# The weight blocks of the last turn's experts, on VectorE in place of ScalarE

## What was changed

ScalarE's order:

```diff
             last = TILES - 1
-            blocks(last - 2, 2, 0)
-            blocks(last - 2, 2, 1)
             copy_transposes(last, 0)
             exponential(last, 1)
...
             gelu(last - 2, 3)
-            blocks(last - 2, 3, 0)
             copy_transposes(last, 2)
             exponential(last, 3)
-            blocks(last - 2, 3, 1)
...
             change_tile(last)
-            blocks(last - 1, 0, 0)
-            blocks(last - 1, 0, 1)
             copy_transposes(last, 14)
             exponential(last, 15)
             gelu(last - 1, 1)
-            blocks(last - 1, 1, 0)
-            blocks(last - 1, 1, 1)
...
             gelu(last - 1, 7)
-            blocks(last - 1, 7, 0)
-            blocks(last - 1, 7, 1)
             next_rows(last)
```

VectorE's order:

```diff
             weights(last - 2, 2)
+            blocks_here(20, 25)
+            blocks_here(25, 30)
...
             maximum(last, 3)
             weights(last - 2, 3)
+            blocks_here(30, 35)
+            blocks_here(35, 40)
             next(steps, None)
             next(steps, None)
             next(steps, None)
             dots_half(last - 2, 4, 0)
             maximum(last, 4)
...
             weights(last - 2, 5)
+            blocks_here(50, 55)
+            blocks_here(55, 60)
             maximum(last, 7)
...
             weights(last - 2, 7)
+            blocks_here(70, 75)
+            blocks_here(75, 80)
             maximum(last, 12)
...
             weights(last - 1, 0)
+            blocks_here(0, 5)
+            blocks_here(5, 10)
             maximum(last, 15)
...
             weights(last - 1, 3)
+            blocks_here(30, 35)
+            blocks_here(35, 40)
             next(last_steps, None)
...
             weights(last - 1, 6)
+            blocks_here(60, 65)
+            blocks_here(65, 70)
             next(last_steps, None)
             commit_experts(last, 0)
```

More of the change, by code:

```diff
@@ L612, in _ @@
             exponential(last, 5)
-            blocks(last - 2, 4, 0)
             copy_transposes(last, 5)
             exponential(last, 6)
-            blocks(last - 2, 4, 1)
             gelu(last - 2, 5)
-            blocks(last - 2, 5, 0)
             copy_transposes(last, 6)
             exponential(last, 7)
-            blocks(last - 2, 5, 1)
             copy_transposes(last, 7)
@@ L630, in _ @@
             gelu(last - 2, 6)
-            blocks(last - 2, 6, 0)
             copy_transposes(last, 10)
             exponential(last, 11)
-            blocks(last - 2, 6, 1)
             gelu(last - 2, 7)
@@ L637, in _ @@
             exponential(last, 12)
-            blocks(last - 2, 7, 0)
             next_rows(last - 1)
@@ L641, in _ @@
             exponential(last, 13)
-            blocks(last - 2, 7, 1)
             copy_transposes(last, 13)
@@ L658, in _ @@
             gelu(last - 1, 2)
-            blocks(last - 1, 2, 0)
-            blocks(last - 1, 2, 1)
             expert_scores(last)
             gelu(last - 1, 3)
-            blocks(last - 1, 3, 0)
-            blocks(last - 1, 3, 1)
             gelu(last - 1, 4)
-            blocks(last - 1, 4, 0)
-            blocks(last - 1, 4, 1)
             gelu(last - 1, 5)
-            blocks(last - 1, 5, 0)
-            blocks(last - 1, 5, 1)
             gelu(last - 1, 6)
-            blocks(last - 1, 6, 0)
             softmax_exp(last)
-            blocks(last - 1, 6, 1)
             gelu(last - 1, 7)
-            blocks(last - 1, 7, 0)
-            blocks(last - 1, 7, 1)
             next_rows(last)
@@ L1204, in _ @@
             weights(last - 2, 4)
+            blocks_here(40, 45)
+            blocks_here(45, 50)
             next(steps, None)
@@ L1242, in _ @@
             weights(last - 1, 1)
+            blocks_here(10, 15)
+            blocks_here(15, 20)
             dots_half(last - 1, 2, 0)
```

## What the kernel has to compute

```python
q = (x @ Wq + bq).reshape(B, S, N_HEADS, D_QUERY)          # 8 heads of 64
s1 = jnp.einsum('bshd,nd->bshn', q[..., :32], K1)          # 64 keys each
s2 = jnp.einsum('bshd,nd->bshn', q[..., 32:], K2)
v1, i1 = jax.lax.top_k(s1, 10)
v2, i2 = jax.lax.top_k(s2, 10)
...
vals, best = jax.lax.top_k(all_scores, 10)                 # of the 10 x 10 sums
expert_idx = jnp.take_along_axis(all_indices, best, axis=-1)
scores = jax.nn.softmax(vals, axis=-1)
h = jnp.einsum('bsd,bshkd->bshk', x, W_down[expert_idx])
h = jax.nn.gelu(h, approximate=False) * scores
out = jnp.einsum('bshk,bshkd->bsd', h, W_up[expert_idx])
```

## The kernel as it stood

| | before |
|---|---|
| median of 3 runs | 1444.07 us (1439.72 to 1447.5) |
| the profiled execution | 1441.37 us, its span 1439.6 us |
| TensorE busy | 1216.1 us, 84% |
| VectorE busy | 983.5 us, 68% |
| ScalarE busy | 703.6 us, 49% |
| GpSimd busy | 642.0 us, 45% |
| gathers (L308) | 640, mean 993 ns |
| blocks on ScalarE (L446) | 560, mean 389 ns |
| dot products (L808) | 640, mean 421 ns |

### Its profile

How to read it: one execution, slowest core, us unless ns; L and a number is a source line. 1 busy time by engine, 2 the same in 40 slices (tenths; PEclk the granted TensorE clock), 3 DMA queues, 4 the chain that set the end, 5 groups by cost and what they waited for, 6 DMA issues and landing times.

```text
span 1439.6 us, 23937 instructions
## 1 busy us (share of the span) xinstructions
PE 1216.1 (84%) x7630; PEld 892.3 (62%) x7630; DVE 983.5 (68%) x4037; ACT 703.6 (49%) x1308; POOL 642.0 (45%) x658
## 2 busy tenths in 40 slices
PE   4996898888889999899999999999999888754554
PEld 3552574565567667767776786677667766643443
DVE  5653232446876997698769877986997697478454
ACT  1223123433444776477647755764686476723100
POOL 1000000000054657465646545654666465777775
PEclk9998998998999999999999999999999999987777
DMA  9102010000054656455646545654665465766775
GB/s 353 52 22 99 0 48 1 1 5 15 1 147 129 184 162 216 134 172 153 191 139 171 154 145 167 180 158 134 182 168 159 131 177 150 205 198 190 203 203 171
DMA packets 68289, 196.89 MB, mean 137 GB/s; under 512 B 12273, under 2 KB 23889, under 8 KB 67538
## 3 DMA queue, kind: packets, MB, share of 16 engines
q0 software_dynamic: 51536, 169.06, 40.9%
q1 hardware_dynamic: 15362, 22.23, 4.4%
q10 hardware_dynamic: 1280, 4.20, 1.2%
HBM read 189.15 MB, written 2.10 MB: 133 GB/s over the span
## 4 chain that ended last, share of the span: by engine, by line
PE 52%; DVE 23%; ACT 10%; issue 5%; DMA 4%; POOL 3%; DVEq 2%; SPq 0%; POOLq 0%; ACTq 0%
PE ps L1334 17%; PE ps L1622 9%; PE ps L1363 6%; PE ps L1582 6%; DVE nmx L968 5%; DVE region L808 5%; ACT T L483 4%; PE ps L1357 3%; DMA region<-in_table,experts 3%; PE ps L1604 3%; POOL region L308 3%; DVE T L1010 2%; ACT L483 2%; DVE topi L1018 2%; ACT T L489 2%
## 5 line engine op out<-in xcount | busy, mean ns | idle before, releaser
L308 POOL DMA_INDIRECT region<-in_table,experts x640 | 635.5, 993 | 688.9 <-issue 438.7
L1622 PE MATMUL ps<-region 128*128 128x256 f32 x1260 | 317.1, 404 | 74.4 <-DVE region L829 42.8
L1622 PEld LDWEIGHTS ps<-region 128*128 128x128 f32 x1260 | 247.4, 202 | 151.8 <-ACT region L446 53.7
L808 DVE CUSTOM_DVE_ANT_0 region<-region,xc 128x256 f32<-128x256 f32 x640 | 236.4, 421 | 64.9 <-DMA region<-in_table,experts 61.8
L968 DVE TENSOR_REDUCE nmx<-ps 128x1 f32<-128x1024 f32 x128 | 156.4, 1222 | 100.2 <-PE ps L1582 97.1
L489 ACT ACTIVATE T<-ps 128x1024 f32<-128x1024 f32 x128 | 130.2, 1017 | 134.8 <-PE ps L1363 134.7
L1363 PE MATMUL ps<-ident,T 128*128 128x128 f32 x1088 | 149.8, 283 | 39.2 <-ACT T L483 38.4
L446 ACT ACTIVATE region<-ident,hdot 128x128 f32<-128x128 f32 x560 | 173.3, 389 | 15.7 <-DVE hdot L818 15.7
L1363 PEld LDWEIGHTS ps<-ident,T 128*128 128x128 f32 x1088 | 120.9, 144 | 96.2 <-ACT T L483 58.0
L483 ACT ACTIVATE T<-ps,nmx 128x1024 f32<-128x1024 f32 x128 | 142.4, 1112 | 67.0 <-DVE nmx L968 65.8
L1582 PE MATMUL ps<-kT,T 64*128 64x512 f32 x256 | 147.7, 657 | 27.4 <-ACT T L483 18.3
(11 more groups left out here) (203 smaller groups left out, 1608.9 us busy)
## 6 DMA issues: line engine op xcount, KB each, us to landing
region<-in_table,experts POOLq DMA_INDIRECT x640, 3.7
qT_swap<-T ACTq DMA_DIRECT2D x16, 256.0 KB, 3.4
w2ox<-in_ctx SPq DMA_DIRECT2D x1, 2048.0 KB, 14.2
region<-in_Wff SPq DMA_DIRECT2D x1, 2048.0 KB, 10.8
vecs<-in_vecs POOLq DMA_DIRECT2D x1, 1152.0 KB, 8.0
T<-in_x SPq DMA_DIRECT2D x1, 1024.0 KB, 5.6
region<-in_WkT SPq DMA_DIRECT2D x1, 1024.0 KB, 8.3
T<-in_Wk SPq DMA_DIRECT2D x1, 1024.0 KB, 10.3
```

The costliest lines, as they stand in the source:

```text
L308: pool.indirect_dma_start(rows[:, slot, :], None, a["table"], bass.IndirectOffsetOnAxis(experts[:, g * TOPK + i:g * TOPK + i + 1], 0)).the ...
L808: ins = dve.tensor_tensor_reduce(rows[:, slot, 0:D], rows[:, slot, 0:D], xc[:], 1.0, 0.0, ALU.mult, ALU.add, hdot[:, j:j + 1])
L1622: pe.matmul(expert_sum, rows[:, slot, 0:P], rows[:, slot, D:2 * D], start=False, stop=(j == NE - 1), skip_group_check=True).then_inc(rows_ ...
```

## Timing with the edit

The kernel now needs 1.2% more time.

The kernel with the change takes 1462.03 us (median of 4 runs, 1456.71 to 1465.44) against 1444.78 us before (4 runs): 17.25 us more, a ratio of 1.012 (95% interval 1.0076 to 1.0164). The forecast was 1451 us. The profiled execution has a span of 1458.0 us, 18.4 us more than that of before.

What follows compares the result with a forecast made beforehand. The turn's chain of heads through TensorE, VectorE and ScalarE, then GpSimd's gathers, set the end. 2 us in the turn plus 5.7 us of GpSimd waiting is 7.7, less about 1: 1451 us, 0.5% slower, range 1440 to 1458.

Steps and rivals of the forecast that it cites:

- In the turn, VectorE's added work and ScalarE's relief nearly cancel, and 2 us are lost: Last attention turn: blocks added to VectorE's order nearly cancel against ScalarE's relief; sum 2 us later, an estimate.
- Ten blocks were put at 2.35 us with their drain: Each moved group of ten blocks costs VectorE 2.27 us, about 2.35 with the drain, against ScalarE's 3.03.
- Behind the turn, 9.4 us more before the commit of the last tile's experts, 3.7 us of slack, and so 5.7 us of waiting: Choice of the last tile's experts: four groups add 9.4 us; beyond 3.7 us of slack, GpSimd waits 5.7 us.
- Less about 1 us where blocks are ready sooner for TensorE: Taken off the 7.7 us sum of turn and wait: about 1 us, for blocks ready sooner for TensorE.
- Gathers behind the commit can't win the wait back: The 80 gathers behind GpSimd's wait go at GpSimd's own pace, so they can't recover the 5.7 us.
- The way to the other side: ScalarE bounds the turn: relief brings it 12 us sooner, less 5.7, about 1437 us; faster by over 0.5%: chance 0.12.

## Afterwards

### Why the prediction was wrong

The forecast was 1451 us, 1440 to 1458; the kernel took 1462.03 us. The direction was right, the size was less than half.

**The cause, as measured.** VectorE is the engine that sets the pace in two stretches, and the change puts blocks into both. In the first half of the last attention turn it is busy 90% of the time (45.05 of 50 us from 1150 to 1200) with the maxima, the dot products and the choice of experts. With the turn's blocks alone moved to it the kernel took 1452.45 us against 1442.44 on the same chip, and with only the four groups of the turn's first half moved it took 1452.48 us against 1442.76. While it chooses the last tile's experts it has almost no gaps; with only the blocks behind the turn moved the kernel took 1448.95 us against 1442.44. The rest of the moved blocks are nearly free: with only the two groups behind the turn moved that stand outside that choice, it took 1442.18 us against 1442.76.

**In the turn, VectorE's added work and ScalarE's relief nearly cancel, and 2 us are lost.** This is the step that failed: the turn's term measured 10.0 us. It set VectorE's added work against ScalarE's relief, as if relief were worth something by itself. With the turn's blocks built by neither engine the kernel took 1441.94 us against 1442.44: 24 us less work for ScalarE were worth nothing, and each of the turn's maxima that were compared stood within 0.3 us of its old place. With ScalarE building as before and VectorE doing the same scaling beside it, into a buffer that nobody reads, it took 1455.92 us: VectorE's time alone is enough for the loss. Whether relief gives some of it back once VectorE is late, at most the 3.5 us between this run and 1452.45, stays open. Waits of ScalarE for VectorE's weights had been read as time that would come back. But where ScalarE had waited 3.27 us for the weights of a group, it waited 4.97 us for TensorE once the group's blocks were gone, and the copy behind started when it always did. ScalarE's blocks do stand in the chain of waits before (2.95 us of it at 1241.25), which was no proof either: behind a piece of the chain another wait can end at the same time.

**The cost per block and where it falls in the turn.** Ten blocks were put at 2.35 us with their drain. Four groups stand between the maxima of the first and the ninth head, 9.4 us; the delay from one to the other is 5.9 us in the full change and 6.3 us with the first half's groups alone, as VectorE had gaps there. The largest, 1.79 us, took the first group almost whole: it moved the next maximum by 0.45 us. The prediction named the blocks ahead of the maxima and the full first half, and only the belief in the cancelling kept this delay out of its sum.

**The clock, left out of the sum.** Between the maxima of the tenth and the eleventh head (numbers 9 and 10) the full change loses 2.7 us in which VectorE got no more to do. Behind a pause of TensorE of 2.82 us its granted clock fell from 1.00 to 0.50 (2.4 to 1.2 GHz) for ten microseconds, and eight transposes took 1.94 us in place of 1.06; such longer work of TensorE makes the whole 2.7 us. In all four kernels in which VectorE does more in the turn's first half the clock fell to 0.50 between 1206 and 1220 us, and in before and the three others it was 1.00 on the mean from 1150 to 1250 us. That the pause is the cause is only argued: at 1176.50 us of the same trace TensorE had paused 3.24 us and the clock stayed at 1.00, while behind the same pause of 3.24 us in the kernel with the turn's blocks alone moved it fell to 0.50 in the window from 1180 to 1182. The Trainium skill, "TensorE: Matmul & The Clock Gate", section "HAM oscillation — how this bites in real kernels", has it that waits between bursts of matmuls can bring the slow clock back. These traces agree for two of the three pauses named here and not for the third. In the full change a late VectorE costs twice, once by its own delay and once by the slow clock that came with it.

**Behind the turn, 9.4 us more before the commit of the last tile's experts, 3.7 us of slack, and so 5.7 us of waiting.** The mechanism was right and the size near. From the start of the choice to the commit it is 9.2 us more; GpSimd's wait ahead of the last tile's first gather was 7.24 us, of which 0.3 is there at every gather, and 6.9 us of it are lost. The slack had been counted from the commit's start to the gather's start; but the gather follows the commit by 1.17 us, so the slack was 2.6 us and not 3.7. The Trainium skill's "Trainium Architecture — The Big Picture", section "Inside one NeuronCore", has each engine run its own instruction stream and meet the others only through semaphores; this 1.17 us is one such meeting. There was a second wait below the first: the slot that this gather fills was freed by blocks that now stand in the same choice, at about 1340 us, and would alone have held the gather some 2 us; the commit let it go only at 1344.93.

**Less about 1 us where blocks are ready sooner for TensorE.** No run shows this term. In the full change the last tile's first gather is 17.7 us late and the last one 18.4 us, so nothing came back.

**Gathers behind the commit can't win the wait back.** Right: they go 1.31 us apart on the mean in either kernel from the last tile's first to its last.

**The way to the other side,** that ScalarE bounds the turn and relief makes it 12 us faster, fell with the 1441.94 us of the kernel in which neither engine builds the turn's blocks.

### What to carry to other kernels

Before work is moved between engines, ask of each stretch apart what the time is when the old owner does nothing in place of it: relief has a worth of its own, and here it was nil (1441.94 us against 1442.44), though the relieved engine stood on the chain of waits. Then look at the receiver stretch by stretch: ten blocks cost all of their 2.3 us where it had no gaps ahead of something that others wait for (four groups ahead of the commit: 9.2 us), and almost nothing where it waited anyway (0.45 us behind the turn's first maximum). An average over the whole program (VectorE 68%, ScalarE 49%) says that one engine has more room than the other, not where.

### What the runs showed of the hardware

- In a run of ten blocks of 128 x 128 in float32 VectorE takes 0.225 us a block (2.23 to 2.27 us for ten) and ScalarE 0.30 us (3.03 us for ten), a ratio of 1.35. The Trainium skill, "Trainium Architecture — The Big Picture", section "The five engines, in one table", calls VectorE up to about three times faster per element in simple arithmetic; at blocks this small the trace shows much less of it, and the faster engine was still the wrong place.
- TensorE's granted clock can fall from 1.00 to 0.50 in the middle of attention work: in the full change it did so behind a pause of 2.82 us and stayed there for ten microseconds. Behind a pause of 3.24 us it stayed at 1.00 in that trace and fell to 0.50 in the trace with the turn's blocks alone moved.
- From the start of a VectorE copy of 0.19 us that signals to the start of the GpSimd gather that waited for it it was 1.17 us in one trace and 1.18 us in another.
